# A mixture-of-experts loop: gathers two experts further ahead, expert weights loaded by the pair

**Trace summary.** The page is one execution under the profiler, slowest core; times in us unless marked ns, Lnnn a source line. Parts: engine busy times, 40 slices in busy tenths (PEclk is TensorE's granted clock), DMA queues, the critical chain, the costliest instruction groups (busy, mean ns, idle before and its releaser), DMA issues.

```text
span 879.8 us, 15776 instructions
## 1 busy us (share of the span) xinstructions
PE 815.2 (93%) x6176; PEld 572.4 (65%) x6176; DVE 392.1 (45%) x877; ACT 249.3 (28%) x462; POOL 256.4 (29%) x221
## 2 busy tenths in 40 slices
PE   5899999999999999999999999999899989988992
PEld 4666676676667676665644667776676767766760
DVE  2466473856647374652567622323222222222234
ACT  2336252442625254352213011121121112111210
POOL 2201212121111212100104424555445445444440
PEclk9999999999999999999999999999999999999997
DMA  9650000000000000210006059999999999999738
GB/s 341 250 205 13 13 2 1 14 1 13 3 13 1 1 14 1 91 37 13 1 12 253 11 201 371 308 307 303 299 296 303 292 292 292 301 298 291 198 64 278
DMA packets 46919, 131.88 MB, mean 150 GB/s; under 512 B 8690, under 2 KB 10226, under 8 KB 46864
## 3 DMA queue, kind: packets, MB, share of 16 engines
q1 hardware_dynamic: 32672, 106.16, 33.7%
q0 software_dynamic: 14192, 24.94, 13.3%
HBM read 114.53 MB, written 24.90 MB: 158 GB/s over the span
## 4 chain that ended last, share of the span: by engine, by line
PE 73%; DMA 16%; DVE 4%; issue 3%; ACT 2%; POOL 2%; SPq 0%; DVEq 0%; POOLq 0%; ACTq 0%
DMA arena<-x3n_rows,arena 11%; PE s_all L1113 11%; PE job_bank L940 8%; PE job_bank L1018 6%; PE job_bank L975 5%; PE job_bank L1023 4%; PE job_bank L1127 3%; PE job_bank L1126 3%; PE job_bank L916 3%; PE job_bank L911 3%; PE job_bank L1042 3%; DMA sums<-arena 3%; PE job_bank L921 2%; PE job_bank L983 2%; PE s_all L1067 2%
## 5 line engine op out<-in xcount | busy, mean ns | idle before, releaser
L1113 PE MATMUL s_all<-arena 128*128 128x128 f32 x1536 | 182.1, 275 | 0.4 <-ACT arena L604 0.4
L1113 PEld LDWEIGHTS s_all<-arena 128*128 128x128 f32 x1536 | 176.7, 192 | 1.1 <-issue 1.1
L503 POOL DMA_INDIRECT sums<-arena x63 | 99.9, 1586 | 152.5 <-DVE arena L835 122.6
L465 POOL TENSOR_TENSOR arena<-arena,rden 128x512 f32<-128x512 f32 (+1 forms) x40 | 38.3, 956 | 324.4 <-DVE rden L689 324.4
L825 DVE TENSOR_TENSOR arena<-arena,s_all 64x256 f32<-64x256 f32 x64 | 22.8, 356 | 202.5 <-ACT arena L614 202.5
L534 ACT COPY arena<-job_bank 128x512 f32<-128x512 f32 (+3 forms) x146 | 70.9, 502 | 88.5 <-PE job_bank L911 28.3
L604 ACT COPY arena<-job_bank 128x512 f32<-128x512 f32 x64 | 37.3, 585 | 163.8 <-PE job_bank L1099 163.8
L494 POOL DMA_INDIRECT arena<-x3n_rows,arena x64 | 67.3, 1051 | 43.8 <-issue 34.8
L643 DVE COPY arena<-job_bank 128x384 f32<-128x384 f32 (+4 forms) x120 | 67.8, 569 | 18.7 <-PE job_bank L1023 10.0
L1099 PEld LDWEIGHTS job_bank<-cst,arena 128*128 128x128 f32 x256 | 29.5, 140 | 63.6 <-DMA arena<-x3n_rows,arena 37.7
L940 PE MATMUL job_bank<-arena 128*128 128x512 f32 x160 | 70.6, 596 | 0.0
(11 more groups left out here) (126 smaller groups left out, 1068.8 us busy)
## 6 DMA issues: line engine op xcount, KB each, us to landing
arena<-experts_w SPq DMA_DIRECT2D x64, 640.0 KB, 7.0
arena<-experts_w SPq DMA_DIRECT2D x64, 512.0 KB, 6.0
arena<-mw SPq DMA_DIRECT2D x5, 960.0 KB, 15.6
arena<-woT SPq DMA_DIRECT2D x1, 2560.0 KB, 11.2
sums<-arena SPq DMA_DIRECT2D x8, 256.0 KB, 10.3
x3n_rows<-arena SPq DMA_DIRECT2D x8, 256.0 KB, 2.0
sums<-x_all SPq DMA_DIRECT2D x2, 1024.0 KB, 9.2
arena<-sums SPq DMA_DIRECT2D x2, 1024.0 KB, 6.6
```

What stands on the lines that cost most here:

```text
L503: nc.gpsimd.indirect_dma_start(sums[e % 2], bass.IndirectOffsetOnAxis(row_of[:, e:e + 1], 0), eo[:, e % G], None, bounds_check=TOK - 1, oo ...
L1113: last = mm(gu_bank[r % 2][:, m * P:(m + 1) * P], w[:, k, m], gxT[:, r % 2, k * P:(k + 1) * P], start=k == 0, stop=k == KD - 1)
```

**Starting point.**

| | before |
|---|---|
| median time | 885.48 us |
| time of the profiled execution | 881.62 us |
| its span | 879.8 us |
| TensorE busy | 815.2 us (93%) |
| GpSimd busy | 256.4 us (29%) |
| granted TensorE clock, mean | 0.993 |
| expert weights | 64 transfers of 640 KB (7.0 us from issue to landing), 64 of 512 KB (6.0 us) |
| gathers | 64, 6.5 us from issue to landing |
| scatter-adds | 63, 7.3 us from issue to landing |
| gathers and scatter-adds together | 24.94 MB |

**Task.**

```python
buf_tok = jnp.full((E, CAP), T, jnp.int32).at[sorted_e, pos].set(sorted_tok, mode='drop')
buf_w = jnp.zeros((E, CAP), x.dtype).at[sorted_e, pos].set(sorted_w, mode='drop')
xp = jnp.concatenate([xf, jnp.zeros((1, h), x.dtype)], axis=0)
gx = xp[buf_tok]                                        # E=64, CAP=128, h=512
gu = jnp.einsum('ech,ehi->eci', gx, gate_up_proj)       # 512 -> 384
g, u = jnp.split(gu, 2, axis=-1)
hid = jax.nn.silu(g) * u
eo = jnp.einsum('eci,eih->ech', hid, down_proj) * buf_w[..., None]
routed = jnp.zeros((T + 1, h), x.dtype).at[buf_tok.reshape(-1)].add(eo.reshape(-1, h))[:T]
```

**Patch.** The gathers of the first six experts are issued ahead of the loop instead of the first four, and in it the gather of expert e+6 goes ahead of the scatter-add of expert e; the number of `gx` buffers stays four. A pair of experts is loaded as a whole, in four transfers of equal size, once the second of its experts has its down product; one semaphore per pair buffer replaces the two for its halves, and the second wait in `down_product` falls away.

```diff
 R = 8
 G = 4
+LEAD = 2
 Q = R // 2
 WPAIR = 2 * KD * 2 * FI + 3 * D
-WEVEN = KD * 2 * FI + D
-WPARTS = 2
+WPARTS = 4
...
-            def load_half(i, q, half):
-                a, b = (0, WEVEN) if half == 0 else (WEVEN, WPAIR)
+            def load_pair(i, q):
                 for c in range(WPARTS):
-                    of = slice(a + c * (b - a) // WPARTS, a + (c + 1) * (b - a) // WPARTS)
-                    sp.dma_start(w_pair[q][:, of], experts_w[bass.ds(i * Q + q, 1), :, of].rearrange("o p n -> p (o n)")).then_inc(w_loaded[q][half][0], 16)
+                    of = slice(c * WPAIR // WPARTS, (c + 1) * WPAIR // WPARTS)
+                    sp.dma_start(w_pair[q][:, of], experts_w[bass.ds(i * Q + q, 1), :, of].rearrange("o p n -> p (o n)")).then_inc(w_loaded[q][0], 16)
...
             with sp.Fori(1, E // R) as i:
                 for q in range(Q):
 
-                    sp.wait_ge(eo_filled[0], i * R + (2 * q + 1 - R))
-                    load_half(i, q, 0)
                     sp.wait_ge(eo_filled[0], i * R + (2 * q + 2 - R))
-                    load_half(i, q, 1)
+                    load_pair(i, q)
...
-            for e in range(G):
+            for e in range(G + LEAD):
                 gather(e)
             pool.wait_ge(sums_stored[0], 32)
             for e in range(E - 1):
-                if e + G < E:
-                    gather(e + G)
+                if e + G + LEAD < E:
+                    gather(e + G + LEAD)
                 add(e)
...
-                of_r = w_loaded[r // 2][r % 2]
-                pe.wait_ge(of_r[0], at(of_r, i, 16 * WPARTS))
+                pe.wait_ge(w_loaded[r // 2][0], at(w_loaded[r // 2], i, 16 * WPARTS))
                 pe.wait_ge(gxT_copied[0], at(gxT_copied, i, r + 1))
...
-                if r % 2 == 0:
-                    pe.wait_ge(w_loaded[r // 2][1][0], at(w_loaded[r // 2][1], i, 16 * WPARTS))
```

More of the change, by code:

```diff
@@ L355, in build @@
         sums_stored = sem("sums_stored")
-        w_loaded = [[sem(f"w_loaded{q}_{half}", 16 * WPARTS) for half in range(2)] for q in range(Q)]
+        w_loaded = [sem(f"w_loaded{q}", 16 * WPARTS) for q in range(Q)]
         gx_loaded = [sem(f"gx_loaded{r}", 16 * R // G) for r in range(G)]
@@ L420, in _ @@
                     for q in range(2):
-                        load_half(0, q, 0)
-                        load_half(0, q, 1)
+                        load_pair(0, q)
             for h in range(2):
```

**Predicted.** The prediction took late gathers to hold the expert loop from 560 to 820 us: up to 18.3 us would go, perhaps 15 us stay saved with DMA limiting next, giving 870 us, between 864 and 882.

**Effect.** Change in run time: -3.0%.

| | before | after |
|---|---|---|
| median time (six executions each) | 885.39 us | 857.45 us |
| ratio, 95% interval | | 0.9698 (0.9654 to 0.9743) |
| time of the profiled execution | 881.62 us | 860.75 us |
| its span | 879.8 us | 858.2 us |
| share of the chain of waits: TensorE / DMA | 73% / 16% | 90% / 2% |

(A ratio leaves disturbed executions, in which the chip was in a slower state, out, so it can differ a little from the quotient of two medians.)

The account below looks back on a forecast made before the run.

Parts of the forecast that it names:

- The mechanism as predicted: Expert loop: gathers issued after the scatter-add of seven experts earlier, not five, gain about 9.5 us, so gather waits should vanish.
- First step that failed: the DMA limit: Expert loop: DMA, 98% busy at about 298 GB/s, may limit next; a 4.75 us step would need 330; perhaps 15 us stays.
- Second step that failed: Expert loop, 560 to 820 us: TensorE's idle time of 18.3 us taken as the most that vanishing gather waits could save.
- The loading by pairs: Weight loads: whole pairs delay the first half by one step, inside the some 29 us lead, and move the same bytes.
- The case for slower: Scatter-add chain: bursts of whole pairs stretch one from 8.0 beyond 10.6 us, step over 5.3 us, about 891 us; slower 0.10.

**Why the prediction had the direction right and the size too small.**

**The main cause.** The loop waited for gathered rows that came too late, and issuing each gather two experts earlier took every one of these waits away. With that part of the change alone the kernel took 855.29 us, against 890.07 before on the same chip (ratio 0.9613, 0.9534 to 0.9691), and its loop of experts was 26.8 us shorter (299.2 us from the first turn to the last one shown, against 326.0). The mechanism as predicted is right: issued ahead of the same scatter-add, but for an expert two steps later, a gather may take some 9.7 us longer, and TensorE then steps through the experts every 4.84 us without a wait.

**Why the gathers were late.** They landed late because the weights were moved beside them. With seven eighths of the later weight columns left out and the old lead, a gather landed in 4.5 us instead of 6.5, the waits fell to 1.0 us and the kernel took 858.87 us. What it is that the two share, the DMA engines or the memory, no run separates. The change does not make the gathers faster: they land in 7.7 us at the median after it, but with two steps to spare.

**First step that failed: the DMA limit.** The prediction took 298 GB/s at a DMA share of 0.98 for nearly all that the DMA gives, and kept about 15 of 18 us of saving for that reason. But the rate was what the waiting loop asked for. The changed kernel moves 324 to 326 GB/s from 560 to 800 us, and the one with the gathers' earlier issue alone 362 GB/s from 520 to 560 us, at shares of 1.01 to 1.03. That the share says little about what is left, the run with the cut weights shows too: 0.58 at 111 GB/s. The kernel before itself had moved more than 298 GB/s, in the first 20 us of its loop (stretch; busy PE, PEld, DVE, ACT, POOL; clock, DMA share, GB/s):

```profile
520.00:540.00 20.00, 18.21 (x130) 14.90 (x129) 5.11 (x11) 4.23 (x8) 7.96 (x7) 1.00 1.03 373
```

The other sign in its trace were the waits of the queue that issues the weights from 540 to 850 us (total us, times, longest us):

```profile
SPq L396 <- PE job_bank L1127: 221.8, 53, 6.1
```

The weight loads waited for TensorE's down products, 221.8 of 310 us; nothing in the loop waited for a weight. So the rate of the weights followed TensorE and not the other way round. The Trainium skill, Perfetto Trace Analysis, Identifying the Most-Contended Engine, says to judge DMA by the bandwidth used and not by occupancy, since 16 engines make occupancy misleading; these runs agree. By the Trainium skill, DMA: Bandwidth & Descriptors, Specifications, a core's share of the memory is about 358 GB/s. The kernel before moved 373 GB/s over 20 us with this one core at work, so here that figure is no ceiling; the rate that the loop wants, some 325 GB/s, lies below both.

**Second step that failed, and the larger: the waits were mis-sized.** The prediction summed TensorE's idle time from 560 to 820 us, 18.3 us. Two things are missing. The loop starts before 560 us, with its first turn at 517.60, and two more waits stand there, 1.79 and 1.33 us, which makes 21.4. And a wait costs more than its idle time, as TensorE's timeline before shows (start us, us):

```profile
696.00 2.84 PE L1113 MATMUL s_all<-arena 128*128 128x128 f32 x24
...
701.46 0.66 PE L1099 MATMUL job_bank<-cst,arena 128*128 128x128 f32 x4 [0.90 <-DMA arena<-x3n_rows,arena]
...
701.96 2.84 PE L1113 MATMUL s_all<-arena 128*128 128x128 f32 x24
...
705.50 1.02 PE L1127 MATMUL job_bank<-arena 128*128 128x512 f32 x2
706.35 0.60 PE L1099 MATMUL job_bank<-cst,arena 128*128 128x128 f32 x4
706.79 2.84 PE L1113 MATMUL s_all<-arena 128*128 128x128 f32 x24
```

From one expert's products to the next are 4.83 us without a wait (701.96 to 706.79), and 5.96 with one (696.00 to 701.96). The wait thus cost 1.13 us, of which only 0.90 stand as idle time; the other 0.2 are overlap lost at the restart: without a wait the turn begins 0.17 us before the products ahead of it end (706.35 against 705.50 + 1.02), after a wait it can't. The waits for gathers from 515 to 856 us before (total us, times, longest us) show weight loads that waited where TensorE itself had no idle time:

```profile
PEld job_bank L1099 <- DMA arena<-x3n_rows,arena: 37.7, 30, 3.0
...
PE job_bank L1099 <- DMA arena<-x3n_rows,arena: 21.2, 19, 2.2
```

The weight loads waited 30 times, TensorE 19 times. The whole loop lost 26.8 us, 5.4 more than the idle time, which is 0.18 us for each of the 30. The prediction had a better measure in hand, its two lengths of a step, 5.26 us with waits and 4.75 without: over the 49 steps of these 260 us they differ by 25 us. (Undisturbed steps take 4.84 us by the starts of the turns, and the 49 steps from the turn at 559.42 us to the one at 819.19 lost some 23.) Of the 12.5 us between the 15.4 forecast and the 27.9 measured, some 3 come from the first step, which kept 15 of 18.3, and 8.5 from this one, 18.3 where the loop lost 26.8.

**What lies between 26.8 and 27.9.** The medians differ by 27.9 us, the two profiled executions by 20.9. The profiled execution before was 3.8 us below its median, the one after 3.3 us above. In the latter the first turn began 3.2 us later (520.84 against 517.60) and its first step took 1.6 us longer (5.83 against 4.21), which takes 26.8 down to 22.0; at the last turn shown the two are 21.9 us apart. The later start is not the change's doing: the whole 3.2 us stand already at 56 us, ahead of everything that was changed (the same products start at 56.32 us where they started at 53.06), and from 20 to 40 us the granted clock was 0.83 in the one and 1.00 in the other.

**The loading by pairs.** The prediction took it for neutral, since it moves the same bytes and the weights come early. Alone, with the gathers at their old distance, it made the kernel slower, if little: ratio 1.007 (1.0021 to 1.012). In its trace the waits for gathers are up from 37.7 to 50.3 us, and TensorE's clock no longer holds everywhere: after a wait of 2.54 us the granted clock was 0.71 of full speed in the next 5 us, between the two levels of 1.2 and 2.4 GHz, and 24 products took 3.94 us instead of 2.68. These are single executions, 22 us apart where the ratio stands for some 6, so they show more than the usual difference. With the gathers issued two experts earlier, the steps are 4.84 us with either loading. Whether the pairs cost anything in the full change can't be told from the ratios: 0.9698 (0.9654 to 0.9743) with them, 0.9613 (0.9534 to 0.9691) without, and the intervals overlap.

**The case for slower.** The prediction's strongest way to a slower kernel was that bursts of weights stretch the scatter-adds, of which each waits for the one two before it, beyond 10.6 us, two steps of 5.3. They took 8.1 us at the median in the changed kernel and 9.4 at most from 560 to 800 us, so it did not come about. (The 891 us named for it do not follow from a step of 5.3 us: 64 steps of 0.04 us more than the 5.26 before add under 3 us to 885.)

**What to carry to other kernels.**

Before a busy DMA is called the limit, look who waits: if the loads wait for the compute engine and no product waits for a load, the rate is set by the loop, and a late transfer may be cured by issuing it earlier, as here. Price a wait by the distance between the same instruction of two steps, with and without it, over the whole loop, and not by the idle column. A part of a change that merely regroups transfers can hurt a small late transfer beside it (0.7% here), unless that one has been given slack.

**What the runs showed of the hardware.**

- The share of DMA time does not measure headroom: 0.58 at 111 GB/s, 0.98 at 298, 1.01 to 1.02 at 324 to 326, 1.03 at 362 and 373.
- A gather of an expert's rows took 4.5 us to land at the median while the core moved 111 GB/s in all, 6.5 at 298 GB/s, and 7.7 to 7.9 at some 324.
- With the loading by pairs alone, TensorE idled 2.54 us up to 679.31 us, and its granted clock was 0.71 from 680 to 685 us. The length of an idle time alone does not tell what follows: in the same execution the clock was 0.66 from 566 to 571 us behind one of 2.02 us, and 1.00 from 633 to 638 us behind one of 2.36 us; in the kernel before, one of 2.22 us left it at 1.00.
